# Second attention: head sums of batch 1 ahead of Y(2)'s statistics, operands of batches 1 and 3 turned and read in another order, squares from the copy

**Profile.** One profiled execution on the slowest core, in us unless ns is written; L12 is line 12 of the kernel. 1 busy time (PEld: TensorE's weight loads), 2 busy tenths in 40 slices (PEclk: granted clock), 3 DMA queues, 4 the chain that ended last, 5 costly groups with the idle time before them and its releaser, 6 DMA issues.

```text
span 233.5 us, 4533 instructions
## 1 busy us (share of the span) xinstructions
PE 213.4 (91%) x1814; PEld 144.1 (62%) x1814; DVE 139.7 (60%) x306; ACT 118.3 (51%) x169; POOL 73.5 (31%) x137
## 2 busy tenths in 40 slices
PE   7979987979999999999998799978979999999995
PEld 6644354535345348444766567755666898999884
DVE  2889988625383595699471573653834464356424
ACT  2286778983761851465127348438465624224230
POOL 7464147403000591691173164110404040031000
PEclk9999999999999999999999999999999999999999
DMA  6910660000006107000702500000000000000000
GB/s 220 401 83 3 139 231 3 1 0 3 0 5 150 31 6 178 4 0 18 167 0 72 114 4 0 3 0 3 3 1 3 0 0 25 0 0 27 22 0 22
DMA packets 5920, 11.33 MB, mean 49 GB/s; under 512 B 792, under 2 KB 4988, under 8 KB 5132
## 3 DMA queue, kind: packets, MB, share of 16 engines
q1 hardware_dynamic: 5900, 11.06, 16.6%
HBM read 10.42 MB, written 0.63 MB: 47 GB/s over the span
## 4 chain that ended last, share of the span: by engine, by line
PE 66%; DVE 15%; ACT 9%; issue 4%; POOL 2%; DMA 2%; ACTq 0%; DVEq 0%
PE banks L1607 14%; PE banks L1353 10%; PE banks L1321 7%; PE banks L1381 6%; PE banks L1371 5%; PE banks L1466 5%; ACT probs L633 4%; ACT probs L677 3%; PE banks L1645 3%; PE banks L1659 3%; PE banks L1470 2%; DVE qss L791 2%; PE banks L1261 2%; PE banks L1411 2%; DMA x<-in_x 2%
## 5 line engine op out<-in xcount | busy, mean ns | idle before, releaser
L966 DVE TENSOR_TENSOR probs<-probs,eb 128x1024 f32<-128x1024 f32 x24 | 31.6, 1354 | 3.1 <-ACT probs L633 2.8
L677 ACT ACTIVATE probs<-banks,shift 128x1024 f32<-128x1024 f32 x24 | 25.7, 1111 | 13.8 <-PE banks L1470 13.8
L633 ACT ACTIVATE probs<-banks,key_shift,kin 128x1024 f32<-128x1024 f32 x24 | 28.1, 1201 | 6.1 <-PE banks L1374 4.5
L1321 PE MATMUL banks<-qt,kT 64*128 64x512 f32 x96 | 25.9, 632 | 1.9 <-ACT probs L633 1.8
L1353 PE MATMUL banks<-probs,kvt 128*64 128x512 f32 (+1 forms) x128 | 23.3, 496 | 0.0
L463 POOL TENSOR_TENSOR o_raw<-o_raw,spread 128x256 f32<-128x256 f32 x16 | 15.2, 982 | 24.0 <-DMA spread<-softmax_inverse_sums 24.0
L1466 PE MATMUL banks<-qt 32*128 32x256 f32 (+1 forms) x256 | 13.9, 341 | 3.9 <-DVE qt L956 2.0
L1607 PE MATMUL banks<-keys_space,wb 128*128 128x256 f32 x72 | 17.3, 382 | 0.0
L710 ACT ACTIVATE o_raw<-banks 128x512 f32<-128x512 f32 x12 | 7.2, 598 | 19.5 <-PE banks L1607 19.5
L1242 PE MATMUL banks<-wa,on 128*128 128x512 f32 x32 | 15.6, 605 | 1.4 <-DVE probs L799 1.2
L1353 PEld LDWEIGHTS banks<-probs,kvt 128*64 128x64 f32 x128 | 7.8, 137 | 12.9 <-issue 12.2
(11 more groups left out here) (226 smaller groups left out, 409.0 us busy)
## 6 DMA issues: line engine op xcount, KB each, us to landing
spread<-softmax_inverse_sums SPq DMA_DIRECT2D x8, 512.0 KB, 5.8
eb<-bias_table SPq DMA_DIRECT2D x4, 512.0 KB, 6.3
wb<-in_wb SPq DMA_DIRECT2D x1, 1842.0 KB, 9.5
wa<-in_wa SPq DMA_DIRECT2D x1, 1192.0 KB, 6.5
x<-in_x SPq DMA_DIRECT2D x1, 512.0 KB, 3.8
out<-x SPq DMA_DIRECT2D x4, 128.0 KB, 1.8
rows<-in_rows SPq DMA_DIRECT2D x1, 456.0 KB, 4.5
softmax_inverse_sums<-zin SPq DMA_DIRECT2D x16, 4.0 KB
```

The source lines that it names most:

```text
L633: nc_.activation(pb[c], sc[:, 1024 * (c % 2):1024 * (c % 2 + 1)], ACT.Exp, bias=key_shift[:, b, k:k + 1], scale=kin[:, b, k:k + 1]).then_i ...
L677: nc_.activation(pb[2 * (0, 2, 1)[n] + i], pair_of(("s", b, n, i)), ACT.Exp, bias=shift2[:, 3:4]).then_inc(s["pair_act"], 1)
L966: v.tensor_tensor(p, p, w, ALU.mult).then_inc(s["mult_done"], 1)
L1321: last = mm(out.rearrange("p (m i) -> p m i", m=rhs.shape[1]), lhs, rhs, start=True, stop=True)
```

**Starting point.**

| what | value |
|---|---|
| time, median of 3 | 235.27 us (235.21 to 235.56) |
| profiled execution, own time / span | 235.19 us / 233.5 us |
| busy: TensorE, VectorE, ScalarE, GpSimd | 91%, 60%, 51%, 31% of the span |
| TensorE's granted clock | 9 tenths or more in all 40 slices |
| chain that ended last | TensorE 66%, VectorE 15%, ScalarE 9%, issue 4% |
| one group of products with the values, 32 matmuls (chain) | 1.44 us |
| turning one batch's operands, 4 matmuls (chain) | 0.59 to 0.60 us |
| reading them out: copy and product (chain) | 0.33 us and 1.14 us |
| ScalarE from its last roots' start to their end | 0.25 and 0.26 us in a row |

**Task.**

```python
def _rms(x, w):
    return x * jax.lax.rsqrt(jnp.mean(x * x, axis=-1, keepdims=True) + EPS) * w
...
h = _rms(x, n1_w)                       # x is the layer norm of the first attention's output product
heads = lambda w_: (h @ w_.T).reshape(B, T, HEADS, HD).transpose(0, 2, 1, 3)
q = _rms(heads(wq), qn_w)
k = _rms(heads(wk), kn_w)
v = heads(wv)
scores = jnp.einsum('bhqd,bhkd->bhqk', q, k) * HD ** (-0.5)
scores = jnp.where(causal[None, None], scores, -jnp.inf)
attn = jax.nn.softmax(scores, axis=-1)
ao = jnp.einsum('bhqk,bhkd->bhqd', attn, v).transpose(0, 2, 1, 3).reshape(B, T, C) @ wo.T
x = x + ao                              # columns from 32 on
...
return x + moe                          # gated experts on _rms(x, n2_w)
```

**Change tried.** Five edits. VectorE's sums, roots' use and scaling of batch 1 (`head_sums(1)`, `head_norms(1)`) go ahead of `stats_y(2)`, and `operands_out(1)` goes ahead of `scaled_y(2)`. TensorE turns batch 1's operands ahead of both groups of values of batch 0, and batch 3's ahead of the output product of batch 1 and of both groups of values of batch 2. `operands_out(3)` goes ahead of `add_attention(1)` and `gate_sums(0)`. ScalarE squares the copy in SBUF instead of PSUM, so it waits for the copy, and PSUM comes free with the copy.

```diff
@@ qkv_read(b), ScalarE @@
-                nc_.copy(qk_raw[:, b % 2], group[:, :, 0:2 * D])
+                nc_.copy(qk_raw[:, b % 2], group[:, :, 0:2 * D]).then_inc(s["pair_act"], 1)
                 if b:
                     act.wait_ge(s["s64_ready"], b)
-                nc_.activation(sq2, group[:, :, 0:2 * D], ACT.Square).then_inc(s["pair_act"], 1)
+                act.wait_ge(s["pair_act"], PAIR["p", b][2])
+                nc_.activation(sq2, qk_raw[:, b % 2], ACT.Square).then_inc(s["sq2_ready"], 1)
@@ head_sums(b), VectorE @@
-                dve.wait_ge(s["pair_act"], PAIR["p", b][2])
+                dve.wait_ge(s["sq2_ready"], b + 1)
@@ VectorE's order @@
-            stats_y(2)
             head_sums(1)
             head_norms(1)
+            stats_y(2)
+            operands_out(1)
             scaled_y(2)
             x2_sums(2)
-            operands_out(1)
             x2_scaled(2)
@@
             head_sums(3)
             head_norms(3)
+            operands_out(3)
             add_attention(1)
             gate_sums(0)
-            operands_out(3)
             gate_scaled(0)
@@ TensorE's order @@
             out_product(2)
             round2(0, 2)
+            turn_operands(1)
             values2(0, 0)
-            turn_operands(1)
             values2(0, 1)
@@
             round2(2, 2)
+            turn_operands(3)
             out_product2(1)
             values2(2, 0)
-            turn_operands(3)
             values2(2, 1)
```

More of the change, by code:

```diff
@@ L272, in adaln_ffn @@
             zmax_done zinv_ready zinv_stored zinv_spread on_ready y_done y_parts y_stat y_var y_rstd y_norm x2_done
-            r_stat r_var r_rstd h2_ready h2_turned hT2_ready qkv_done raw_ready ln_done s64_ready r64_ready qkn_ready
+            r_stat r_var r_rstd h2_ready sq2_ready h2_turned hT2_ready qkv_done raw_ready ln_done s64_ready r64_ready qkn_ready
             v2_zeroed v2_cleared sq_x_ready s64_raw newton
```

**Forecast.** TensorE was taken to set the time, with short waits for VectorE's operands and ScalarE's exponents. Gains of 1.15 us at Y(3) and 0.05 us at batch 3 summed to 1.2 us, giving 234.07 us, range 233.6 to 234.7.

**After the run.** Change in run time: -0.23%.

The changed kernel takes 234.60 us, median of nine runs (234.36 to 235.66), against 235.21 us before (235.13 to 235.56). The ratio is 0.9977, 95% interval 0.9968 to 0.9987, so it is faster by 0.54 us (0.31 to 0.75). The forecast was 234.07 us, 1.2 us faster. Run again on another chip beside the kernel before, the ratio was 0.9961 (0.9947 to 0.9975), which is 0.92 us (0.59 to 1.25).

A forecast was written before the change was run, and what follows sets the result against it.

The forecast's parts named there:

- Batch 1's scores start 2.3 us earlier: TensorE, first attention: with earlier sums and operands, batch 1's scores start at about 135.4 us, not 137.76, 2.3 us earlier.
- Y(3), the output product of batch 3 in the first attention, starts 1.15 us earlier, since TensorE waits 0.8 us for GpSimd: TensorE arrives at 142.0, waits 0.8 us for GpSimd's normalised(3); Y(3) starts at 142.8 instead of 143.97, 1.15 us earlier.
- What follows shifts with it: Behind Y(3): a chain through Y(3)'s statistics and TensorE, claimed to shift with Y(3)'s start, 1.15 us.
- Batch 3's reordering brings at most 0.05 us: Batch 3: scaled operands come 0.2 us after TensorE would turn them; at most 0.05 of a 0.26 us wait goes.
- The squares from the copy cost nothing: ScalarE: squares wait for the copy, some 0.15 us later, inside 0.28 us of slack, so no effect.

**Why the prediction was right about batch 1 and wrong about batch 3.**

The kernel became faster by 0.54 us (0.31 to 0.75), 235.21 to 234.60 us, where 1.2 us and a range of 233.6 to 234.7 us were forecast. The direction held, and the range by 0.1 us only; the forecast gain was over twice the measured one. The cause of the gain is that VectorE sums batch 1's squares as soon as they are there, at 126.24 us instead of 131.15, and that TensorE turns batch 1's operands ahead of batch 0's values. The squares had waited behind statistics that need a product ending at 130.3 us, and TensorE had waited 1.70 us and 0.56 us for what hangs on them. Both waits are gone in the changed kernel; no run tells the sums' share from the turn's. The main cause of the shortfall is that batch 3's operands now stand ahead of the gate's sums on VectorE. That gives back 0.38 us, where the forecast had a gain of 0.05 us.

Times below are "counted from the first product" where they compare executions: that is the first attention's first product, behind the first loads and ahead of all that was changed.

- **"Batch 1's scores start 2.3 us earlier": right.** 2.36 us, counted from the first product. The turn, both groups of values and the next scores run without a gap.
- **"Y(3), the output product of batch 3 in the first attention, starts 1.15 us earlier, since TensorE waits 0.8 us for GpSimd": right size and right cause, but the wait was mis-sized.** Y(3) starts 1.18 us earlier, and it does wait for GpSimd, whose scaling of the outputs, normalised(3), ends at 142.98 us: the weight load of Y(3) waited 0.53 us for it. But TensorE itself was done only at about 142.83, so its wait was 0.20 us. It had idled 1.00 us further up, for batch 2's scaled input, whose last VectorE step took 0.94 us beside GpSimd. On an idle GpSimd the same step took 0.42 us; with that, TensorE would have been there 0.52 us sooner (an estimate). So the number came out with a margin of 0.20 us, not of 0.8 us. With normalised(3) cut in two and finished 2.3 us earlier (counted from the first product), Y(3) did not wait for GpSimd any more, yet started 0.21 us later, because VectorE's product ahead of batch 2's root took 0.83 us beside GpSimd instead of 0.42.
- **What caps this stage.** Both chains hang on the scaling of Y(2) on VectorE, which starts at 134.16 us although its root is ready at 132.52, since the changed order reads batch 1's operands first (1.5 us). What the other order would give, no run shows.
- **"What follows shifts with it": right for batch 1's edits.** With batch 3's two edits undone, 1.07 and 1.10 us of the shift lasted to the end in two profiled executions, against 1.15 forecast.
- **"Batch 3's reordering brings at most 0.05 us": the step that failed.** It costs 0.38 us. Its own target came out better than forecast, since batch 3's scores start 0.18 us earlier. But then the turn of the gate's input waits 1.29 us for VectorE, where before it waited 0.64 us for ScalarE. VectorE's sums feed a root on GpSimd (0.20 and 1.01 us, 1.40 us with the hand-overs). The old order read the operands, 1.5 us, inside that time; the new one reads them first and then idles. In the changed kernel a shift of 1.25 us at batch 3's first scores is 0.61 us at this turn and 0.69 us at the end. With batch 3's edits alone the kernel took 235.70 us, 1.0017 of before (1.0004 to 1.0030), and its trace is 0.38 us longer behind the first product. The forecast priced the operands and never asked what they displaced.
- **"The squares from the copy cost nothing": right.** Alone they measured 0.9999 (0.9986 to 1.0011). They take 0.21 of the 0.28 us of slack that was counted on, where 0.15 was forecast.
- **What the forecast left out and no experiment settles: the start, and the spread between timings.** The first product of eight executions started at 10.24 to 11.33 us. In three of them VectorE had waited for the load of the row vectors, which landed at 5.99 us in the changed kernel's first execution, and at 6.30 and 6.83 us in the two with batch 3 undone. The changed kernel started at 10.48 us with that wait and at 10.30 us in another execution without it. In its first profiled execution it gained 0.69 us behind that point and started 0.24 us late, which leaves 0.45 us.
- **How far the timings bear this out.** The same changed kernel gained 0.54 us in one timing and 0.92 us (0.59 to 1.25) in a second one on another chip. So the traces account for 0.51 us of missing gain (1.2 forecast, 0.69 behind the first product: 0.43 us by batch 3's edits, 0.08 us by the shift), and how much of the rest is there at all depends on the timing. Timed side by side, the changed kernel and the one with batch 3 undone gave 0.9961 and 0.9959. The 0.38 us between them is shown by the traces and by the separate timing of batch 3's edits, not by that comparison. Both profiled executions with batch 3 undone started late (11.33 and 10.79 us); whether that is chance stays open.

The Trainium skill, page "SBUF — State Buffer", section "SBUF: two separate sides", says that a VectorE instruction with two inputs in SBUF and a GpSimd instruction that reads SBUF hold a shared pair of ports one at a time, the other blocking. The trace agrees in direction: the scaling of 128x256, two inputs in SBUF, took 0.94 us when it came 0.07 us after GpSimd's normalised(3) began, and 0.42 us on an idle GpSimd.

**What to carry to other kernels.**

Before moving an instruction ahead on an in-order engine, write down what it displaces and who waits for that. Here a read-out of 1.5 us that stood between a sum and the use of its root, taken on another engine, was hidden there; moved ahead of the sum it made the scaled result 1.9 us later (160.85 against 158.94 us behind the first product, with batch 3's edits alone), of which 0.38 us reached the end. A gain passes a stage only up to the slack of each other chain that ends in it, so follow two or three inputs of the next long instruction, not only the one named in the trace. A matmul's line may name no wait where its weight load's line does, so read both. For differences below half a per cent, count times in traces from a common event behind the first loads.

**What the runs showed of the hardware that was not expected.**

- The start scatters more than everything behind it: the first product started at 10.24 to 11.33 us over eight executions of six kernels, while the rest of the time repeated within 0.03 us for each of the two kernels that were profiled twice.
- VectorE's product of 128x256 took 0.83 us beside GpSimd's products of 128x256 and 0.42 us on an idle GpSimd. The gate's scaling of 128x512 issued 0.07 us behind GpSimd's 1.27 us addition took 1.75 us and ended 0.55 us after GpSimd was done; VectorE's multiplication of the same size on an idle GpSimd took 0.69 us.
- A square of 128x512 on ScalarE took 0.63 us from SBUF and 0.62 us from PSUM; what the change of source cost was the wait for the copy, 0.21 us from start to start.
- Five of ten runs of the kernel with normalised(3) in two parts had a mean granted clock of 0.993 and took 236.45 to 237.69 us, against 1.000 and 234.69 to 235.07 us in the other five. Its cause is open.
